# Pairs of groups in an attention loop: four scores and maxima, then two mixes, with another route for the shift

### What does this kernel compute?

```python
q = (query @ Wq).reshape(b, nq, H, HD).transpose(0, 2, 1, 3)
k = (key @ Wk).reshape(b, nk, H, HD).transpose(0, 2, 1, 3)
v = (value @ Wv).reshape(b, nk, H, HD).transpose(0, 2, 1, 3)
attn = jnp.einsum('bhqd,bhkd->bhqk', q, k) * SCALE
attn = jax.nn.softmax(attn, axis=-1)
x = jnp.einsum('bhqk,bhkd->bhqd', attn, v)
x = x.transpose(0, 2, 1, 3).reshape(b, nq, H * HD)
return x @ Wo + bo
```

### What was edited?

`attend` issues four scores with four maxima and then two mixes. The maxima run 12 tiles ahead of the head before instead of 10. ScalarE alone copies the shift out of PSUM, to partitions 32 and 33, and GpSimd copies it from there to 96 and 97; VectorE copies none. The division by the sums comes later in VectorE's order, and `total` moves from the third group to the fifth and waits for both copies.

```diff
-AHEAD = 10
+AHEAD = 12
 # GpSimd
+            def copy_shift(layer, head):
+                r = SIDE + SHIFT
+                pool.wait_ge(v_staged, H * layer + head + 1)
+                pool.wait_ge(shift_sb[0], H * layer + head + 1)
+                nc.gpsimd.tensor_copy(qst[r:r + 2, head, :], qst[SHIFT:LOW, head, :]).then_inc(shift_sb[1], 1)
 # ScalarE, head and stack_shift
-                    if n == 11 and not (isinstance(it, int) and NBUF * it + u == H - 1):
+                    if n == 9 and not (isinstance(it, int) and NBUF * it + u == H - 1):
                         stack_shift(g0 + 1, 4 * it + u + 1)
-                nc.scalar.copy(qst[r:r + 2, bass.ds(head, 1), :].squeeze(1), psum[r:r + 2, head_bank(g0), T:2 * T]).then_inc(shift_sb[1], 1)
+                nc.scalar.copy(qst[SHIFT:LOW, head, :], psum[SHIFT:LOW, head_bank(g0), T:2 * T]).then_inc(shift_sb[0], 1)
 # VectorE, head
-                if left >= 1:
-                    stack_shift(g0 + 1, head + 1)
                 if left >= 2:
-                    for k in range(3, AHEAD):
+                    for k in range(4, 9):
                         head_max(g0 + 2, u, k)
-                if left == 0:
+                if not first:
                     invert_sums(g0 - 1, u + 1)
+                if left >= 2:
+                    head_max(g0 + 2, u, 9)
+                if not first:
                     normalise(g0 - 1, u + 1, head - 1)
+                if left >= 2:
+                    for k in range(10, AHEAD):
+                        head_max(g0 + 2, u, k)
 # TensorE, shift
-                    pe.wait_ge(head_done, g0 - 1)
+                    pe.wait_ge(o_sb, g0 - 1)
+                if g0 >= 4:
+
+                    pe.wait_ge(head_done, g0 - 3)
 # TensorE, mix
                 if g == 0:
                     pe.wait_ge(v_staged, g0 + 1)
+                    if g0 >= 2:
+
+                        pe.wait_ge(head_done, g0 - 1)
 # TensorE, attend
-                for g in range(GROUPS):
+                for g in range(0, GROUPS, 2):
-                    for i in range(2):
+                    for i in range(4):
                         d, k = divmod(AHEAD + 2 * g + i, NMAX)
                         d += 1
                         e, n = divmod(RING + 2 * g + i, SCORES)
                         if left >= e:
                             score(layer, head + e, n, (head + d, k) if left >= d else None)
-                    if g >= 1:
+                    if g >= 2:
                         mix(layer, head, g - 1)
                     elif head >= 1:
                         mix(layer, head - 1, GROUPS - 1)
-                    if g == 4 and left >= 1:
+                    mix(layer, head, g)
+                    if g == 2 and left >= 1:
                         shift(layer, head + 1)
-                    if g == 2 and head >= 1:
+                    if g == 4 and head >= 1:
+                        if left >= 1:
+                            for side in range(2):
+                                pe.wait_ge(shift_sb[side], H * layer + head + 2)
                         total(H * layer + head - 1)
```

More of the change, by code:

```diff
@@ L558, in stage_values @@
                                       vall[layer][:, :, bass.ds(head * HD, HD)]).then_inc(v_staged, 1)
+            def copy_shift(layer, head):
[3 more added lines that the diff above has]
+                nc.gpsimd.tensor_copy(qst[r:r + 2, head, :], qst[SHIFT:LOW, head, :]).then_inc(shift_sb[1], 1)
             def attention(layer):
                 pool.wait_ge(v_sb, CT * CHUNKS)
-                for it in rounds(pool, H // NBUF):
+                for it in range(H // NBUF):
                     for u in range(NBUF):
+                        if layer + it + u:
+                            pool.wait_ge(shift_sb[1], H * layer + NBUF * it + u)
                         stage_values(layer, it, u)
+                        copy_shift(layer, NBUF * it + u)
             nc.gpsimd.iota(index[:], pattern=[[1, NE]], base=-NE, channel_multiplier=0,
@@ L658, in head @@
                         finish(g0 - 1)
-                    if n == 11 and not (isinstance(it, int) and NBUF * it + u == H - 1):
+                    if n == 9 and not (isinstance(it, int) and NBUF * it + u == H - 1):
                         stack_shift(g0 + 1, 4 * it + u + 1)
             def stack_shift(g0, head):
-                r = SIDE + SHIFT
                 act.wait_ge(shift_ps, g0 + 1)
-                nc.scalar.copy(qst[r:r + 2, bass.ds(head, 1), :].squeeze(1), psum[r:r + 2, head_bank(g0), T:2 * T]).then_inc(shift_sb[1], 1)
+                nc.scalar.copy(qst[SHIFT:LOW, head, :], psum[SHIFT:LOW, head_bank(g0), T:2 * T]).then_inc(shift_sb[0], 1)
             def finish(g0):
@@ L969, in max_second_part @@
                                         ALU.subtract).then_inc(max_split, 1)
[L971 to L975, removed]
             def invert_sums(g0, u):
@@ L1001, in head @@
                     row_max(g0 + 1, u + 1)
-                    if not first:
-                        invert_sums(g0 - 1, u + 1)
                 if left >= 2:
@@ L1007, in head @@
                     max_first_part(g0 + 1, u + 1)
-                    if not first:
-                        normalise(g0 - 1, u + 1, head - 1)
                     max_second_part(g0 + 1, u + 1)
                 if left >= 2:
-                    for k in (1, 2):
+                    for k in (1, 2, 3):
                         head_max(g0 + 2, u, k)
-                if left >= 1:
-                    stack_shift(g0 + 1, head + 1)
                 if left >= 2:
-                    for k in range(3, AHEAD):
+                    for k in range(4, 9):
                         head_max(g0 + 2, u, k)
-                if left == 0:
+                if not first:
                     invert_sums(g0 - 1, u + 1)
+                if left >= 2:
+                    head_max(g0 + 2, u, 9)
+                if not first:
                     normalise(g0 - 1, u + 1, head - 1)
+                if left >= 2:
+                    for k in range(10, AHEAD):
+                        head_max(g0 + 2, u, k)
             def add_bias(b):
@@ L1046, in attention @@
                 head_max(H * layer + 1, 1, 0)
-                stack_shift(H * layer, 0)
                 for k in range(1, AHEAD):
```

### What did one profiled run look like?

One profiled execution on the slowest core, in us unless ns is written; L12 is line 12 of the kernel. 1 busy time (PEld: TensorE's weight loads), 2 busy tenths in 40 slices (PEclk: granted clock), 3 DMA queues, 4 the chain that ended last, 5 costly groups with the idle time before them and its releaser, 6 DMA issues.

```text
span 712.3 us, 14994 instructions
## 1 busy us (share of the span) xinstructions
PE 653.7 (92%) x5873; PEld 452.5 (64%) x5873; DVE 529.1 (74%) x1068; ACT 414.0 (58%) x784; POOL 43.9 (6%) x67
## 2 busy tenths in 40 slices
PE   4999998999999999977878999999999858599997
PEld 4888886655555655545656555555555434499997
DVE  4656564889999999723558899999999065568784
ACT  4323234278888888851322688888888623346663
POOL 3000000000000000000000000000000330300000
PEclk9999998589999999997995799999999989599999
DMA  6567678223234237490000232322420100204430
GB/s 214 203 212 255 207 253 221 54 45 90 73 64 89 54 82 174 128 230 12 0 1 0 47 85 51 91 61 76 90 46 2 58 32 1 89 0 163 158 122 17
DMA packets 40025, 68.56 MB, mean 96 GB/s; under 512 B 12177, under 2 KB 23065, under 8 KB 36889
## 3 DMA queue, kind: packets, MB, share of 16 engines
q1 hardware_dynamic: 39960, 67.68, 34.4%
HBM read 50.50 MB, written 17.04 MB: 95 GB/s over the span
## 4 chain that ended last, share of the span: by engine, by line
PE 85%; DVE 8%; DMA 3%; ACT 2%; issue 1%; SPq 1%; DVEq 0%; ACTq 0%
PE psum L1245 83%; DVE mx L948 2%; DMA k_parts<-arena 1%; PE psum L1264 1%; DVE pbuf L1076 1%; DMA pbuf<-in_ctx 1%; PE psum L1296 1%; DMA kst<-k_parts 1%; DVE x L1033 0%; DVE stats L837 0%; DVE rs L855 0%; DVE rs L846 0%; ACT pbuf L655 0%; DVE rs L1131 0%; DVE w_rows L1186 0%
## 5 line engine op out<-in xcount | busy, mean ns | idle before, releaser
L948 DVE TENSOR_REDUCE mx<-psum 128x1 f32<-128x512 f32 x512 | 315.6, 681 | 18.7 <-PE psum L1245 17.8
L655 ACT ACTIVATE pbuf<-psum 128x512 f32<-128x512 f32 x512 | 274.7, 603 | 61.9 <-PE psum L1245 50.3
L1245 PE MATMUL psum<-kst,qst 50*128 50x256 f32 x1024 | 209.2, 328 | 3.0 <-DVE mx L948 1.9
L1245 PE MATMUL psum<-qst,kst 50*128 50x256 f32 x1024 | 202.7, 320 | 0.9 <-ACT pbuf L655 0.5
L1245 PEld LDWEIGHTS psum<-qst,kst 50*128 50x128 f32 x1024 | 143.6, 192 | 90.0 <-ACT pbuf L655 80.4
L1245 PE MATMUL psum<-pbuf,vst 128*17 128x256 f32 x2048 | 163.2, 393 | 0.0
L1245 PEld LDWEIGHTS psum<-kst,qst 50*128 50x128 f32 x1024 | 149.5, 200 | 11.7 <-DVE mx L948 3.1
L1245 PEld LDWEIGHTS psum<-pbuf,vst 128*17 128x17 f32 x2048 | 34.5, 96 | 35.7 <-issue 1.8
L557 POOL COPY vst<-values 128x512 f32<-128x512 f32 (+1 forms) x32 | 19.7, 618 | 522.1 <-PE psum L1245 420.0
L634 ACT ACTIVATE arena<-psum,zero_col 128x512 fp32r<-128x512 f32 x16 | 11.0, 690 | 44.0 <-PE psum L1245 44.0
L1245 PE MATMUL psum<-x_hi,expert_hi 128*128 128x256 f32 x144 | 30.9, 297 | 0.1
(11 more groups left out here) (193 smaller groups left out, 879.1 us busy)
## 6 DMA issues: line engine op xcount, KB each, us to landing
k_parts<-arena SPq DMA_DIRECT2D x16, 1024.0 KB, 4.7
kst<-k_parts SPq DMA_DIRECT2D x64, 256.0 KB, 4.5
kst<-k_parts SPq DMA_DIRECT2D x64, 128.0 KB, 4.6
pbuf<-in_ctx SPq DMA_DIRECT2D x8, 512.0 KB, 4.4
expert_raw<-in_L_ffn_gate_w SPq DMA_DIRECT2D x4, 512.0 KB, 3.9
expert_raw<-in_L_ffn_up_w SPq DMA_DIRECT2D x4, 512.0 KB, 4.8
expert_raw<-in_L_ffn_down_w SPq DMA_DIRECT2D x4, 512.0 KB, 5.7
pbuf<-in_L_ffn_gate_w SPq DMA_DIRECT2D x4, 512.0 KB, 4.0
```

Of the source, the lines that this page charges most:

```text
L655: nc.scalar.activation(pbuf[:, g % NBUF, n % 2 * BANK:(n % 2 + 1) * BANK], score_bank(g0, n), ACT.Exp, scale=SCALE).then_inc(probs, 1)
L948: nc.vector.tensor_reduce(mx[:, u % 2, k:k + 1], max_bank(g0, k), AX.X, ALU.max).then_inc(max_part, 1)
L1245: return nc.tensor.matmul(o, lhsT, rhs, start=start, stop=stop, **k)
```

### How fast was the old version?

| What | Value |
|---|---|
| Median of 3 runs | 717.41 us (715.03 to 717.44) |
| Profiled execution, its span | 714.1 us, 712.3 us |
| TensorE busy | 653.7 us (92%) |
| VectorE busy | 529.1 us (74%) |
| ScalarE busy | 414.0 us (58%) |
| GpSimd busy | 43.9 us (6%) |
| Stretch 200 to 240 us: TensorE, VectorE, ScalarE busy | 40.00, 39.04, 33.31 us |
| Same stretch, granted clock | 1.00 |
| `total` of two heads in a row starts at | 220.53 and 231.53 us |
| Exp of one score tile, L655 | 603 ns mean, 274.7 us for 512 |

### What did the forecast say?

A three-bank wait loop was taken to bound each attention head: 10.8 us plus total 0.55 and shift 0.1, 11.5 us, up to 12.2 with ScalarE's holds. Over about 30 heads this added 15 to 36 us: 742 us, range 712 to 762.

### What happened to the run time?

Slower: a run takes 5.6% more time than it did.

The changed kernel takes 758.6 us (median of four executions) against 716.92 us before (four executions): the ratio is 1.0563, with a 95% interval of 1.0517 to 1.061. One of its four executions took 2,662 us, for a reason that no run shows; it counts in the median and stays out of the ratio.

What follows compares the result with a forecast made beforehand.

Steps and rivals of the forecast that it cites:

- The loop through three banks: In attention, a burst's fourth maximum waits until VectorE has read its first: 2.71 us per burst, 10.8 us per head.
- ScalarE's copies: In each attention head, two ScalarE copies wait for a mix pair's end; each may hold a burst by 0.3 to 0.4 us.
- The point: The forecast time of the whole changed kernel: 742 us, with slower by over 0.5% given a chance of 0.70.
- VectorE's freed 0.42 us: In each attention head, the shift copy leaves VectorE; by busy time alone a head would fall to about 10.3 us.
- GpSimd's copy of the shift: In the attention loop, GpSimd's copy has a whole burst to finish and costs nothing.
- The other side: In attention, VectorE never drains and bounds a head at 10.3 us: about 697 us; faster by over 0.5% had chance 0.23.

### Why was the prediction right, and where it was off?

The main cause of the 41.7 us is the pairing of two groups, not the shift's new route. With the pairing alone undone the kernel took 711.67 us, 46.9 us less than with it and 5.7 us less than before the change. A head grew from 11.0 to 12.22 us: 0.60 us of it went when two of ScalarE's copies were put later, and the other 0.62 us is a loop through three banks. A burst below is what the pairing makes of two groups: four scores with four maxima, then two mixes.

**The loop through three banks: right.** The prediction put a burst's cycle at 2.71 us: the fourth maximum waits until VectorE has read the first of the same burst, and behind it two mixes come next in TensorE's order. With ScalarE's two copies (of the mixed sums and of the shift) moved two tiles and one tile later in its order, the bursts took 2.74 and 2.75 us, where neither shift nor total falls in. With VectorE and ScalarE also reading only half of each tile, a read shrank from 0.68 to 0.42 us and a burst from 2.74 to 2.47 us. The loop counts one read per burst, and one read's saving came off. The terms held too. The read took 0.69 us and the wake-up of TensorE, from the read's end to its next matmul, 0.06 us where the prediction had 0.66 and 0.08. For a mix that another mix follows it had estimated 0.42 us: a pair takes 0.99 us (201.92 to 202.91 in the run with the copies later) where one took 0.56.

The Trainium skill, Perfetto Trace Analysis, section Optimization Strategy, says that the same gap repeating on the engine that should be saturated can mean too few buffers for the next tile. The trace agrees as far as the gap goes: VectorE's gap behind a mix pair returns from head to head, in the head shown 0.39 us in the second burst and 1.12 us behind the total. That a further buffer would close it, no run here shows.

**ScalarE's copies: right in kind and size.** The prediction said that two copies that wait for the end of a mix pair may each hold a burst by 0.3 to 0.4 us. ScalarE stood 0.81 and 0.71 us before them, with further Exps behind them in its order and the scores' banks thereby unread. With the two copies two tiles and one tile later these waits were gone, a head fell from 12.22 to 11.62 us, 0.30 us per copy, and the kernel by 17.3 us.

The Trainium skill, TensorE: Matmul & The Clock Gate, section Architectural detail: the array is 16× 32×32, not 1× 128×128, says that ScalarE's queue is a strict FIFO. The trace agrees: no Exp starts in the 0.81 us before the copy.

**The point was too low: the copies' holds were mis-sized in it.** The prediction gave 11.5 to 12.2 us a head and, from 0.5 to 1.2 us more over about 30 heads, 15 to 36 us; its 742 us is the middle. The copies' holds entered as a chance ("may"), so the middle counts half of them. Both showed: 0.60 us a head, on top of 11.62 us where the sum had 11.5. A head took 12.22 us, 1.22 us more than before, and from its first mix to its last transposes each loop became 18.9 and 18.7 us longer, 37.6 us together. The prediction put nothing outside the heads, and some 4 us came there: two more maxima stand ahead of each loop's first mix, so that from the first maximum to the first mix it takes 20.4 and 23.4 us instead of 19.2 and 22.1 us, and the stages up to the first loop and between the loops took 0.6 and 1.2 us longer, which no run explains. So the measured 758.6 us lay only 3.4 us below the upper bound of 762 us, and the range held with little to spare: its upper end has no term for what came outside the heads.

**VectorE's freed 0.42 us: over-sized, off the path.** By busy time alone, the prediction said, a head would fall from 11.0 to 10.3 us. Even without pairing it took 10.75 us: groups around the maxima's small operations took 1.33 and 1.47 us (the second with the shift in it) instead of 1.23, and VectorE idled 0.45 us behind the total. With pairing the saving went into waiting.

**GpSimd's copy of the shift: right.** It was to have a whole burst to finish and to cost nothing. It takes 0.40 us, starts 0.49 us after ScalarE's copy starts, and ends at 220.05 us, where the total that waits for it starts at 222.10 us.

**The other side did not happen.** The strongest way to a faster kernel was that VectorE never drains, and 697 us. VectorE idled 55.3 us for TensorE before its maxima in the changed kernel, 17.8 us before the change.

What stays open: with the copies later, the fourth score waits for ScalarE until 204.11 us and the fourth maximum for VectorE until 204.24 us, so the two rings of banks hold a burst only 0.13 us apart. No run lengthened or shortened one alone, and none gave either ring a fourth bank.

### What carries over to other kernels?

Before batching one kind of work to save turns between two kinds, count the batch against the ring of buffers between producer and consumer. Here a batch of four with three buffers put one full read, the wake-up and everything behind it in the producer's order into one loop: 0.58 + 0.69 + 0.06 + 0.43 + 0.99 = 2.75 us, instead of two groups of 1.23 us. Whether the batch would pay with a fourth buffer was not tested. When a producer's order is changed, go through each consumer's order too: a copy that waits for something the producer now does later holds all reads behind it. Here an edit of two lines, which puts two such copies later, gave 17.3 us back.

### What did the runs show that had not been expected?

With the two copies later, halving the columns that VectorE and ScalarE read took off 44.5 us, where 30 to 36 us had been expected from the heads alone. The heads kept to the expectation: 16 reads a head became 0.26 us shorter each on VectorE alone, 4.2 us, and a head only 1.08 us shorter. The surplus came mainly from ahead of the loops' first mixes, 9.0 us in all. The change without its pairing was worth less than expected: 711.67 us, where 698 to 708 us had been expected.
